# A convolution, attention and mixture-of-experts kernel: two normalisings and half of V's spreading moved from VectorE to ScalarE

## Chip, cores and metric

One NeuronCore of one Trainium2 chip. The metric is the device time of one execution in microseconds. PE is TensorE (PEld its weight loads), DVE VectorE, ACT ScalarE, POOL GpSimd, SP the engine that issues most DMAs.

## What is computed

Two layers on an input of 4 images, 256 channels, 64 x 64 points, all in f32. Layer 0 is a group norm, a deformable 3x3 convolution (18 offsets a point, bilinear sampling), a batch norm, a ReLU and a residual. Layer 1 takes the points as 4 x 4096 tokens of 256:

```python
t = t + attn(ln(t))      # windows of 64 tokens, 8 heads of 32, shifted by 32
t = t + moe(ln(t))       # 8 experts, the best 2 of each token

qkv = xw @ w_qkv.T + b_qkv
sim = einsum(q, k) * scale + rel_pos            # -inf where masked
out = einsum(softmax(sim), v) @ w_out.T + b_out

combine = zeros(N, E).at[rows, top2].set(rw)    # gates of the two best experts
out = tokens + sum_e combine[:, e:e+1] * (gelu(tokens @ w1[e] + b1[e]) @ w2[e] + b2[e])
```

`ln` is (t - mean) / sqrt(var + 1e-5) over the 256 channels of a token, without a scale or shift of its own. The weights of a softmax row sum to 1, so a bias on V may be added to the product of the softmax and V instead.

## The kernel before

`conv_stage` (L96) does layer 0 and leaves the convolution's raw output in DRAM. `token_stage` (L699) does the rest and is what the change touches.

The token stage works in tiles of 512 tokens (4 subtiles of 128), 8 to an image, 32 in all. `steps` (L933) unrolls 50 steps. Step `i` holds the attention of tile `i` (steps 0 to 31), one tile's worth of expert work (`expert_slot`, nine slots a step, steps 9 to 40) and the combining of results (steps 18 to 49). Each engine has its own program, written out by hand in its block; an engine runs it strictly in order and waits on semaphores. So the order of the work is the order of the calls in the five `step` functions (SP L1043, POOL L1131, ACT L1244, DVE L1558, PE L1768).

What a step of attention does for tile `i`, and for the tiles that it prepares:

- Softmax of tile `i` in two halves `v`: `score` (PE L1728), `shift` (DVE L1494: scale and bias L1500, row maximum L1502, *the subtraction* L1503), `exp_scores` (ACT L1219), `divide` (DVE L1505), `turn_probs` (PE), `keep_probs` (ACT).
- Tile `i+1`: its normalised rows `nrm` are turned (PE L1694), kept (`keep_normed`, ACT L1201) and multiplied into queries, keys and V. `keep_q`, `keep_k` and `keep_v` take these out of PSUM; keys and V are spread into zeroed tiles `kdiag` and `vdiag`, the keys half by ACT, half by DVE, V by DVE alone (L1464), which adds V's bias.
- The output: `att_t` (ACT L1284) keeps the product of softmax and V, PE multiplies it by `w_out` (L1827), and DVE adds it to the residual (`second_norm`, L1517) and takes statistics (`norm_stats`, L1431).
- The second normalising of tile `i` makes the tokens `ctok`. POOL makes the inverse root `ln_rs` of the variance (L1114), DVE normalises (L1441, L1444), PE turns the tokens (ahead of L1856), ACT keeps them, PE multiplies by the router's weights (L1866). POOL also adds the tokens to the residual, *first* (L1157), which SP stores.
- Routing of tile `i-1`: `take_logits`, `route`, and `places` (DVE L1325), a chain of some 17 small operations that gives each token its slot; *the sum into place* is its third (L1342). POOL then scatters the tokens to their slots (`scatter`, 8 indirect DMAs, L1102).
- Tile `i+2`: POOL adds input and convolution (`add_x`, L1095), PE turns it, ACT keeps it as `xt` (`keep_x`), DVE takes its statistics (`first_stats`), POOL its inverse root, DVE its normalised rows `nrm` (`first_norm`). POOL adds the output's bias to `xt` (`add_bo`, L1119) one step later.

`ln_stats`, `ln_mv`, `ln_var` and `ln_rs` are single buffers that both normalisings share. Combining (`com`) begins on DVE with a copy of the tile's gates, 128x8, into `cgate` (L1572), then *the comparison* (L1575) and three more small operations that make the indices by which POOL gathers results (L1144); later the gates scale the gathered rows (L1614, L1618).

The normalising before is, on DVE:

```python
for u in range(SUBS):
    last = dve.tensor_scalar(dst(u), rows[:, u, :], mv[:, u, 0:1], rs[:, u:u + 1],
                             ALU.subtract, ALU.mult)
last.then_inc(done, 1)
```

## Time and profile before

| | |
|---|---|
| Time, median of 3 runs | 4255.32 us (4238.94 to 4256.56) |
| Profiled execution: its own time | 4271.39 us |
| Its span, first to last instruction | 4269.5 us |
| Mean granted TensorE clock | 0.920 of full |
| Busy, PE / PEld | 3340.9 us (78%) / 2548.5 us (60%) |
| Busy, DVE | 2927.1 us (69%) |
| Busy, ACT | 1742.0 us (41%) |
| Busy, POOL | 2378.1 us (56%) |
| Mean DMA rate | 232 GB/s |

A busy share is an average over stages with different limits. The page's slices, each a fortieth of the span (107 us), tell the stages apart: the convolution fills the first 19, with DMA at 8 or 9 tenths, the token stage the rest. Idle time of an engine counts only where its work stands on the chain that ends the stage.

### The profile page before, as it was taken

The page shows a single profiled execution, that of the slowest core. Times are in us where ns is not written, and L with a number is a line of the kernel's source. Part 1 is how long each engine was busy: PE and PEld are TensorE (multiplying, and loading weights), DVE is VectorE, ACT ScalarE, POOL GpSimd, SP SyncE. Part 2 cuts the span into 40 slices and gives each one's busy share as a digit, 9 for nine tenths or more (in the row PEclk, how much of TensorE's full clock was granted, in tenths as well). Part 3 has the DMA queues.
Part 4 walks back from the last instruction along what each step waited for, and adds up shares of the span by engine and source line. Part 5 has one row for each costly group of instructions (what it writes and reads, how often), then busy time and mean ns, then how long its engine had stood idle before and what let it go on. Part 6 is the DMA issues. An engine that isn't in the chain of part 4 may idle for free.

```text
span 4269.5 us, 69598 instructions
## 1 busy us (share of the span) xinstructions
PE 3340.9 (78%) x21394; PEld 2548.5 (60%) x21394; DVE 2927.1 (69%) x7370; ACT 1742.0 (41%) x3521; POOL 2378.1 (56%) x1974
## 2 busy tenths in 40 slices
PE   5879877887779887877577769998988888886751
PEld 2655656566555666666355547776777666775540
DVE  3967878677876887887477777666777777752222
ACT  2544544444444554454223224444444444432320
POOL 2776778777886787876233343334344544433234
PEclk9999999999999999999787779999999999988985
DMA  6988998899889999897311124444555555456754
GB/s 234 355 321 317 371 360 320 313 354 379 334 295 338 357 355 348 345 357 299 101 50 50 50 78 139 141 140 135 162 164 162 172 167 169 149 179 203 213 175 141
DMA packets 454643, 991.94 MB, mean 232 GB/s; under 512 B 76340, under 2 KB 253940, under 8 KB 453128
## 3 DMA queue, kind: packets, MB, share of 16 engines
q0 software_dynamic: 192000, 675.39, 42.9%
q1 hardware_dynamic: 262280, 312.11, 23.1%
q8 instruction: 179, 2.93, 0.3%
q14 instruction: 184, 1.51, 0.1%
HBM read 825.79 MB, written 161.52 MB: 231 GB/s over the span
## 4 chain that ended last, share of the span: by engine, by line
PE 18%; DVE 12%; issue 8%; POOL 6%; ACT 3%; DMA 3%; SPq 2%; DVEq 0%; ACTq 0%; POOLq 0%
PE py L1680 4%; PE ph L1671 3%; DMA w<-in_w 2%; PE fa L1723 2%; POOL slots L1102 2%; PE ga L1827 2%; POOL got L1144 2%; DVE prob L1503 1%; PE ga L1814 1%; DVE ln_stats L1433 1%; PE fa L1705 1%; DVE top L1502 1%; DVE prob L1500 1%; PE pt L1654 1%; POOL ln_rs L1114 1%
## 5 line engine op out<-in xcount | busy, mean ns | idle before, releaser
L320 POOL DMA_INDIRECT rows<-table,idx_all x1152 | 1484.9, 1289 | 499.1 <-issue 271.8
L489 DVE SCALAR_TENSOR_TENSOR mixed_sb<-rows,wts_all,mixed_sb 128x256 f32<-128x256 f32 x3456 | 1405.2, 480 | 406.1 <-ACT mixed_sb L348 399.8
L651 PE MATMUL ps_conv<-sampled,weights 128*128 128x256 f32 x4608 | 1132.9, 390 | 1.9 <-ACT conv_sb L364 1.3
L651 PEld LDWEIGHTS ps_conv<-sampled,weights 128*128 128x128 f32 x4608 | 860.0, 197 | 105.1 <-issue 5.2
L348 ACT ACTIVATE mixed_sb<-rows,wts_all 128x256 f32<-128x256 f32 x1152 | 553.3, 504 | 528.7 <-DMA rows<-table,idx_all 518.8
L638 PE MATMUL ps_turn<-ident,mixed_sb 128*128 128x128 f32 x2304 | 388.8, 293 | 357.5 <-DVE mixed_sb L489 356.7
L638 PEld LDWEIGHTS ps_turn<-ident,mixed_sb 128*128 128x128 f32 x2304 | 259.2, 146 | 571.9 <-DVE mixed_sb L489 553.0
L1114 POOL TENSOR_TENSOR ln_rs<-ln_var,c_power 128x4 f32<-128x4 f32 x64 | 65.8, 1029 | 773.6 <-DVE ln_var L1439 773.1
L1144 POOL DMA_INDIRECT got<-results,cidx x256 | 254.1, 992 | 323.9 <-DVE cidx L1585 226.0
L1322 DVE TENSOR_TENSOR ys<-py,b 128x256 f32<-128x256 f32 x288 | 121.9, 423 | 434.8 <-PE py L1680 396.5
L1680 PE MATMUL py<-w,hid_t 128*128 x1152 | 318.8, 401 | 46.4 <-DVE ys L1322 38.8
L1671 PE MATMUL ph<-xs_t,w 128*128 128x128 f32 x2304 | 322.3, 285 | 39.3 <-ACT hid_t L1192 39.2
L355 ACT ACTIVATE sampled<-ps_turn 128x512 f32<-128x512 f32 x576 | 335.6, 583 | 32.3 <-PE ps_turn L638 31.9
L1102 POOL DMA_INDIRECT slots<-ctok,scat_idx x256 | 261.5, 1022 | 134.1 <-issue 73.3
L1671 PEld LDWEIGHTS ph<-xs_t,w 128*128 128x128 f32 x2304 | 294.4, 200 | 49.6 <-issue 49.6
L1705 PE MATMUL fa<-nrm_t,wqk 128*128 128x512 f32 x512 | 244.5, 622 | 49.6 <-ACT nrm_t L1203 34.5
L1680 PEld LDWEIGHTS py<-w,hid_t 128*128 128x128 f32 x1152 | 206.3, 200 | 75.0 <-issue 56.6
L1192 ACT ACTIVATE hid_t<-ph,b 128x128 f32<-128x128 f32 x576 | 180.4, 363 | 162.0 <-PE ph L1671 143.2
L1184 ACT ACTIVATE xs_t<-pt 128x256 f32<-128x256 f32 x288 | 110.0, 382 | 292.6 <-PE pt L1654 291.9
L334 ACT ACTIVATE tok<-ps_tok 128x512 f32<-128x512 f32 x119 | 71.0, 596 | 310.1 <-PE ps_tok L600 306.4
L1705 PEld LDWEIGHTS fa<-nrm_t,wqk 128*128 128x128 f32 x512 | 97.5, 197 | 163.3 <-issue 97.8
L1654 PE MATMUL pt<-ident,xs 128*128 128x128 f32 x576 | 122.3, 296 | 84.9 <-DMA w<-in_w 72.3
(188 smaller groups left out, 4402.9 us busy)
## 6 DMA issues: line engine op xcount, KB each, us to landing
w<-in_w SPq DMA_DIRECT2D x288, 256.0 KB
xs<-slots SPq DMA_DIRECT2D x288, 128.0 KB
results<-ys SPq DMA_DIRECT2D x288, 128.0 KB, 3.0
table<-tok SPq DMA_DIRECT2D x68, 512.0 KB, 8.5
rows<-table,idx_all POOLq DMA_INDIRECT x1152, 6.7
raw<-in_x SPq DMA_DIRECT2D x8, 2048.0 KB, 15.4
conv_raw<-conv_sb SPq DMA_DIRECT2D x32, 512.0 KB, 7.6
firsts<-first SPq DMA_DIRECT2D x32, 512.0 KB, 2.7
```

What stands on the lines that cost most here:

```text
L320: pool.indirect_dma_start(rows[:, g % RING, :], None, tables[b], bass.IndirectOffsetOnAxis(idx_all[:, par, r, j, q, t:t + 1], 0))\
L348: act.activation(mixed_sb[:, g % (2 * MIX), :], rows[:, g % RING, 0:C], ACT.Copy, scale=wts_all[:, par, r, j, q, t, 0:1]).then_inc(scaled, 1)
L355: act.activation(sampled[:, pair % FILES, :, :].rearrange("p h n -> p (h n)"), ps_turn[:, pair % MIX, :], ACT.Copy).then_inc(filed, 1)
L489: ins = dve.scalar_tensor_tensor(mixed_sb[:, g % (2 * MIX), :], rows[:, g % RING, corner * C:(corner + 1) * C], wts_all[:, par, r, j, q, t ...
L638: last = pe.matmul(ps_turn[:, pair % MIX, at:at + P], mixed_sb[:, g % (2 * MIX), h * P:(h + 1) * P], ident[:, :], is_transpose=True, start ...
L651: last = pe.matmul(ps_conv[:, m, 0:STEP], weights[:, t, h, m * P:(m + 1) * P], sampled[:, pair % FILES, h, :], start=(t == 0 and h == 0), ...
L1102: pool.indirect_dma_start(slots, bass.IndirectOffsetOnAxis(scat_idx[:, par, k, u:u + 1], 0), tok[:, par, u, :], None).then_inc(scattered[p ...
L1144: pool.indirect_dma_start(got[:, k, u, :], None, results[c // IMG_CHUNKS % KEPT], bass.IndirectOffsetOnAxis(cidx[:, par, k * SUBS + u:k * ...
L1192: last = act.activation(hid_t[:, (par + t + 1) % 2, f, :], ph[:, f * P:(f + 1) * P], ACT.Gelu, bias=b1[:, e, f:f + 1])
L1671: last = pe.matmul(ph[:, f * P:(f + 1) * P], w1[:, r, h, f * P:(f + 1) * P], xs_t[:, (par + t + 1) % 2, h, :], start=(h == 0), stop=(h == ...
L1680: last = pe.matmul(py[:, 0:C], hid_t[:, (par + t) % 2, f, :], w2[:, f, e, :], start=(f == 0), stop=(f == HALVES - 1))
L1705: last = pe.matmul(fa[:, n, :], wqk[:, h, cols], nrm_t[:, h, :], start=(h == 0), stop=(h == HALVES - 1))
```

## The change

Five edits, all in the token stage.

1. Both normalisings go from DVE to ACT. An activation computes `scale * in + bias`, so POOL, which made the inverse root `rs`, now also makes `moved` = 0 - mean * rs, in two more operations on 128x4, each of which waits for the one ahead of it through a semaphore. ACT then makes four activations on 128x256.
2. The first normalising of tile `i+1` is made at the start of step `i` on ACT, ahead of `keep_normed`; before, DVE made it at the end of the step ahead. The second is made on ACT after the combine's output copies and ahead of `keep_x`. As `ln_mv` is shared, DVE waits for the second normalising before it takes the statistics of tile `i+2`.
3. V is spread half by ACT (windows 0 to 3), half by DVE, as plain copies.
4. V's bias is added when ACT keeps the attention's product (`att_t`), in two halves, with the bias as an operand per partition. It is loaded by one DMA instead of two.
5. The copy of the gates goes; the gates are read in `gate_hist`, where routing stored them.

```diff
             def inverse_root(nth, j):
 
                 pool.wait_ge(var_ready[nth], j + 1)
-                pool.tensor_tensor(rs[:, :], var[:, :], power[:, :], ALU.pow).then_inc(rs_ready[nth], 1)
+                pool.tensor_tensor(rs[:, :], var[:, :], power[:, :], ALU.pow).then_inc(rs_taken, 1)
+                pool.wait_ge(rs_taken, 2 * (pool_roots[0] + 1) - 1)
+                pool.tensor_tensor(moved[:, :], mv[:, :, 0], rs[:, :], ALU.mult).then_inc(rs_taken, 1)
+                pool.wait_ge(rs_taken, 2 * (pool_roots[0] + 1))
+                pool.tensor_tensor(moved[:, :], zero[:, 0:SUBS], moved[:, :], ALU.subtract).then_inc(rs_ready[nth], 1)
+                pool_roots[0] += 1
...
+            def normalize(nth, j, rows, dst, done):
+                act.wait_ge(rs_ready[nth], j + 1)
+                for u in range(SUBS):
+                    last = act.activation(dst(u), rows[:, u, :], ACT.Identity,
+                                          bias=moved[:, u:u + 1], scale=rs[:, u:u + 1])
+                last.then_inc(done, 1)
+
+            def first_norm(j):
+                at_least(act, n1_turned, j)
+                normalize(0, j, xt, lambda u: nrm[:, u, :], n1_ready)
...
+            def keep_v(j):
+                act.wait_ge(v_ready, j + 1)
+                for h in range(2):
+                    rows = slice(64 * h, 64 * h + 64)
+                    last = act.activation(vdiag[rows, 0:4, :, HD * h:HD * h + HD],
+                                          fa[rows, 0, :].rearrange("p (w g d) -> p w g d", w=4, d=HD), ACT.Copy)
+                last.then_inc(v_kept_act, 1)
...
                 if front:
+                    first_norm(i + 1)
                     keep_normed(i + 1)
...
-                    act.activation(att_t[:, :, :].rearrange("p h n -> p (h n)"), ga_all, ACT.Copy).then_inc(att_kept, 1)
+                    for h in range(HALVES):
+                        last = act.activation(att_t[:, h, :], ga[:, h, :], ACT.Identity, bias=bv[:, h:h + 1])
+                    last.then_inc(att_kept, 1)
                 slot(4)
                 slot(5)
+                if front:
+                    keep_v(i + 1)
                 slot(6)
...
+                if att:
+                    at_least(act, scattered[par], i // 2 * SCATTER)
+                    normalize(1, i, res[:, par, :, :], lambda u: tok[:, par, u, :], n2_ready)
                 if att and has_input(i):
                     keep_x(i + 2)
...
-                    for bank in range(2):
-                        ws = slice(4 * bank, 4 * bank + 4)
-                        last = dve.tensor_tensor(
-                            vdiag[rows, ws, :, HD * h:HD * h + HD],
-                            fa[rows, bank, :].rearrange("p (w g d) -> p w g d", w=4, d=HD),
-                            bv[rows, :].rearrange("p (g d) -> p g d", d=HD).unsqueeze(1)
-                            .broadcast_to([64, 4, PAIRS, HD]), ALU.add)
-                last.then_inc(v_kept, 1)
+                    last = dve.tensor_copy(vdiag[rows, 4:8, :, HD * h:HD * h + HD],
+                                           fa[rows, 1, :].rearrange("p (w g d) -> p w g d", w=4, d=HD))
+                last.then_inc(v_kept_dve, 1)
...
-                    dve.tensor_copy(cgate[:, par, :], gate_hist[:, which, :])
-
...
-                        dve.scalar_tensor_tensor(acc[:, u, :], got[:, 0, u, :], cgate[:, par, u:u + 1], acc[:, u, :],
+                        dve.scalar_tensor_tensor(acc[:, u, :], got[:, 0, u, :], gate_hist[:, c, u:u + 1], acc[:, u, :],
...
-                    at_least(dve, scattered[par], i // 2 * SCATTER)
-                    normalize(1, i, res[:, par, :, :], lambda u: tok[:, par, u, :], n2_ready)
                     border.end()
...
                 if att and has_input(i):
+                    dve.wait_ge(n2_ready, i + 1)
                     first_stats(i + 2)
-                if att and has_input(i):
-                    first_norm(i + 2)
```

How this moves the instructions at three places of a step with experts and combining; the lines before are those of the kernel before, the others those of the changed one.

POOL, from the second root to `add_bo`, before (`ln_rs` is the root, `first` the sum that is stored, `slots` the scatter, `res` the output's bias):

```order
L1114 TENSOR_TENSOR ln_rs<-ln_var,c_power 128x4 [waits var_ready2]
L1157 TENSOR_TENSOR first<-res,ctok 128x1024 [waits first_out,n2_ready]
L1114 TENSOR_TENSOR ln_rs<-ln_var,c_power 128x4 [waits var_ready1]
L1102 DMA slots<-ctok,scat_idx 67584x256 [waits placed]
L1102 DMA slots<-ctok,scat_idx 67584x256 x7
L1119 TENSOR_TENSOR res<-xt,bo 128x256 [waits n1_ready]
L1119 TENSOR_TENSOR res<-xt,bo 128x256 x3
```

and after the change:

```order
L1117 TENSOR_TENSOR ln_rs<-ln_var,c_power 128x4 [waits var_ready2]
L1119 TENSOR_TENSOR ln_moved<-ln_mv,ln_rs 128x4 [waits rs_taken]
L1121 TENSOR_TENSOR ln_moved<-c_zero,ln_moved 128x4 [waits rs_taken]
L1165 TENSOR_TENSOR first<-res,ctok 128x1024 [waits first_out,n2_ready]
L1117 TENSOR_TENSOR ln_rs<-ln_var,c_power 128x4 [waits var_ready1]
L1119 TENSOR_TENSOR ln_moved<-ln_mv,ln_rs 128x4 [waits rs_taken]
L1121 TENSOR_TENSOR ln_moved<-c_zero,ln_moved 128x4 [waits rs_taken]
L1103 DMA slots<-ctok,scat_idx 67584x256 [waits placed]
L1103 DMA slots<-ctok,scat_idx 67584x256 x7
L1127 TENSOR_TENSOR res<-xt,bo 128x256 [waits n1_ready]
L1127 TENSOR_TENSOR res<-xt,bo 128x256 x3
```

Each root is followed by two more operations that wait on `rs_taken`; `first` and the scatter stand behind them.

ACT, from the last hidden layer of a step to the first exponential of the next, before (`nrm_t` keeps the turned rows of the next tile):

```order
L1192 ACTIVATE hid_t<-ph,b 128x128
L1203 ACTIVATE nrm_t<-fa 128x1024 [waits n1_turned]
L1221 ACT_TABLE_LOAD
L1221 ACTIVATE prob<-prob 128x1024 [waits shifted]
L1230 ACTIVATE rexp<-rexp 128x32 [waits route_in]
```

and after:

```order
L1200 ACTIVATE hid_t<-ph,b 128x128
L1212 ACTIVATE nrm<-xt,ln_moved,ln_rs 128x256 [waits rs_ready1,n1_turned]
L1212 ACTIVATE nrm<-xt,ln_moved,ln_rs 128x256 x3
L1222 ACTIVATE nrm_t<-fa 128x1024 [waits n1_turned]
L1248 ACT_TABLE_LOAD
L1248 ACTIVATE prob<-prob 128x1024 [waits shifted]
```

The first normalising stands ahead of the copy of the turned rows and of the table load for the exponential.

DVE, from the variance of the second normalising to the routing, before (`ys` are expert outputs, `place` begins the routing):

```order
L1439 TENSOR_SCALAR ln_var<-ln_mv 128x4 [waits back_order]
L1322 REGISTER_ALU [waits ys_out1,y_ready]
L1322 REGISTER_ALU
L1322 ISA
L1322 TENSOR_TENSOR ys<-py,b 128x256
L1444 TENSOR_SCALAR ctok<-res,ln_mv,ln_rs 128x256 [waits rs_ready2,scattered1]
L1444 TENSOR_SCALAR ctok<-res,ln_mv,ln_rs 128x256 x3
L1322 REGISTER_ALU [waits ys_out2,y_ready]
L1322 REGISTER_ALU
L1322 ISA
L1322 TENSOR_TENSOR ys<-py,b 128x256
L1340 TENSOR_TENSOR place<-pf,filled 128x32 [waits ranked]
```

and after:

```order
L1476 TENSOR_SCALAR ln_var<-ln_mv 128x4 [waits back_order]
L1359 REGISTER_ALU [waits ys_out1,y_ready]
L1359 REGISTER_ALU
L1359 ISA
L1359 TENSOR_TENSOR ys<-py,b 128x256
L1359 REGISTER_ALU [waits ys_out2,y_ready]
L1359 REGISTER_ALU
L1359 ISA
L1359 TENSOR_TENSOR ys<-py,b 128x256
L1377 TENSOR_TENSOR place<-pf,filled 128x32 [waits ranked]
```

The normalising is gone between the expert outputs; the routing follows them directly.

## Rows read from the trace of the kernel before

**Rows 1.** Windows on the add of L1517, by stage: us, VectorE busy (x).

```profile
2114.00:2508.00 394.00, 9.80 (x8) 0.79 0.16 52
2508.00:3008.00 500.00, 11.02 (x9) 0.96 0.44 135
3008.00:3753.00 745.00, 15.92 (x13) 0.96 0.54 164
```

**Rows 2.** TensorE timeline, step of B: start us, us, work [idle before, releaser].

```profile
2807.80 2.00 PE L1733 MATMUL ga<-kdiag,qt 128*64 128x256 f32 x16
...
2821.04 1.13 PE L1671 MATMUL ph<-xs_t,w 128*128 128x128 f32 x8 [0.24 <-ACT hid_t L1192]
```

**Rows 3.** Timeline of POOL, the same step: root and `first`.

```profile
2790.13 1.04 POOL L1114 TENSOR_TENSOR ln_rs<-ln_var,c_power 128x4 f32<-128x4 f32 x1 [26.02 <-DVE ln_var L1439]
2792.74 2.36 POOL L1157 TENSOR_TENSOR first<-res,ctok 128x1024 f32<-128x1024 f32 x1 [1.57 <-DVE ctok L1444]
```

**Rows 4.** Timeline of VectorE, the same step.

```profile
2791.28 1.38 DVE L1444 TENSOR_SCALAR ctok<-res,ln_mv,ln_rs 128x256 f32<-128x256 f32 x4 [0.28 <-POOL ln_rs L1114]
...
2794.59 0.55 DVE L1342 TENSOR_TENSOR place<-place,region 128x32 f32<-128x32 f32 x1
...
2800.32 1.59 DVE L1444 TENSOR_SCALAR nrm<-xt,ln_mv,ln_rs 128x256 f32<-128x256 f32 x4 [1.13 <-POOL ln_rs L1114]
...
2809.76 1.28 DVE L1500 SCALAR_TENSOR_TENSOR prob<-ga,bias 128x512 f32<-128x512 f32 x2
```

**Rows 5.** Timeline of ScalarE, the same step.

```profile
2803.09 1.02 ACT L1203 ACTIVATE nrm_t<-fa 128x1024 f32<-128x1024 f32 x1 [5.92 <-PE fa L1654]
2804.13 1.28 ACT L1221 ACT_TABLE_LOAD   x1
2805.99 1.06 ACT L1221 ACTIVATE prob<-prob 128x1024 f32<-128x1024 f32 x1 [0.57 <-DVE prob L1503]
...
2807.07 1.50 ACT L1175 ACTIVATE yl<-yl,bn_shift,bn_scale 128x512 f32<-128x512 f32 x2
```

**Rows 6.** Timeline of POOL, a step of C: `first` and `add_x`.

```profile
3243.27 2.35 POOL L1157 TENSOR_TENSOR first<-res,ctok 128x1024 f32<-128x1024 f32 x1 [1.57 <-DVE ctok L1444]
...
3265.32 2.34 POOL L1095 TENSOR_TENSOR xl<-xl,yl 128x1024 f32<-128x1024 f32 x1
```

**Rows 7.** Timeline of VectorE, the same step of C.

```profile
3245.78 0.18 DVE L1342 TENSOR_TENSOR place<-place,region 128x32 f32<-128x32 f32 x1
...
3264.69 3.00 DVE L1572 COPY cgate<-gate_hist 128x8 f32<-128x8 f32 x1
3267.60 0.21 DVE L1575 TENSOR_TENSOR region_of<-row_hist,region 128x64 f32<-128x64 f32 x1
```

**Rows 8.** Groups by line, 3008:3753: xcount | busy us, mean ns | idle.

```profile
L1572 DVE COPY cgate<-gate_hist 128x8 f32<-128x8 f32 x13 | 25.3, 1945 | 0.0
```

**Rows 9.** Timeline of all engines, a step of A: `first` and the sum.

```profile
2266.67 2.34 POOL L1157 TENSOR_TENSOR first<-res,ctok 128x1024 f32<-128x1024 f32 x1 [1.58 <-DVE ctok L1444]
...
2266.80 2.26 DVE L1342 TENSOR_TENSOR place<-place,region 128x32 f32<-128x32 f32 x1
```

**Rows 10.** All engines, 28 us earlier: `add_x`, key products, the subtraction.

```profile
2238.35 2.34 POOL L1095 TENSOR_TENSOR xl<-xl,yl 128x1024 f32<-128x1024 f32 x1
...
2238.64 3.70 PE L1705 MATMUL fa<-nrm_t,wqk 128*128 128x512 f32 x8 [1.42 <-ACT qt L1209]
...
2239.24 2.54 DVE L1503 TENSOR_TENSOR prob<-prob,top 128x1024 f32<-128x1024 f32 x1
```

**Rows 11.** Groups by line, the token stage.

```profile
L1226 ACT ACTIVATE prob_t<-ga 128x512 f32<-128x512 f32 x128 | 71.1, 597 | 53.0 <-PE ga L1654 52.6
...
L1126 POOL TENSOR_TENSOR bias<-bias 128x512 f32<-128x512 f32 x1 | 1.3, 1267 | 6.3 <-ACT bias L1237 6.3
```

**Rows 12.** Timeline of TensorE, A: tokens turned, router's product.

```profile
2266.64 1.97 PE L1654 MATMUL ga<-ident,ctok 128*128 128x128 f32 x8 [3.55 <-DVE ctok L1444]
2271.20 3.55 PE L1866 MATMUL pf<-wr,tok_t 128*128 128x8 f32 x16 [2.59 <-DVE scat_idx L1358]
```

More of the change, by code:

```diff
@@ L753, in token_stage @@
         bqk = sb("bqk", [P, 4])
-        bv = sb("bv", [P, P])
+        bv = sb("bv", [P, HALVES])
         bo = sb("bo", [P, C])
@@ L785, in token_stage @@
         rs = sb("ln_rs", [P, SUBS])
+        moved = sb("ln_moved", [P, SUBS])
         top = sb("top", [P, SUBS * HEADS])
@@ L867, in token_stage @@
         rs_ready = [sem(f"rs_ready{n}") for n in (1, 2)]
+        rs_taken = sem("rs_taken")
         n1_ready = sem("n1_ready")
@@ L877, in token_stage @@
         v_ready = sem("v_ready")
-        v_kept = sem("v_kept")
+        v_kept_act = sem("v_kept_act")
+        v_kept_dve = sem("v_kept_dve")
         scored = sem("scored")
@@ L1233, in _ @@
             keep_x(0)
+            first_norm(0)
             keep_normed(0)
@@ L1241, in _ @@
             keep_k(0)
+            keep_v(0)
             keep_x(1)
@@ L1439, in norm_stats @@
                 dve.tensor_scalar(var[:, :], mv[:, :, 1], LN_EPS, None, ALU.add).then_inc(var_ready[nth], 1)
-            def normalize(nth, j, rows, dst, done):
-                dve.wait_ge(rs_ready[nth], j + 1)
-                for u in range(SUBS):
-                    last = dve.tensor_scalar(dst(u), rows[:, u, :], mv[:, u, 0:1], rs[:, u:u + 1],
-                                             ALU.subtract, ALU.mult)
-                last.then_inc(done, 1)
             def first_stats(j):
@@ L1482, in _ @@
             keep_v(0)
+            dve.wait_ge(n1_ready, 1)
             first_stats(1)
-            first_norm(1)
             GROUP = 2 * HEADS
@@ L1686, in turn_x @@
                 pe.wait_ge(summed, j + 1)
-                at_least(pe, v_kept, j)
+                at_least(pe, v_kept_act, j)
+                at_least(pe, v_kept_dve, j)
                 for u in range(SUBS):
@@ L1808, in step @@
                     pe.wait_ge(p_kept, (i + 1) * SUBS)
-                    pe.wait_ge(v_kept, i + 1)
+                    pe.wait_ge(v_kept_act, i + 1)
+                    pe.wait_ge(v_kept_dve, i + 1)
                     for w in range(WINS):
```

14 lines of the change are left out of this document (5 added, 9 removed).

## Prediction

> **What bounds the kernel now.** The page's slices come first: the convolution fills the first 19 of 40 and the token stage follows. The change touches nothing ahead of that, so only the token stage is read. The windows on the residual add, which runs once in a token step, cut it up [rows 1]: 394 us hold 8 steps of attention alone (49 us each), 500 us hold 9 steps in which experts run too, 745 us hold 13 in which results are combined as well. I call them A, B and C. After C no normalising is left. In each stage I followed the engines' timelines in one plain step to see which wait ends last.
>
> *B.* Half of a step is dense work of TensorE, which begins when ScalarE's hidden layer and key copies release it at 2821.04 [rows 2]. In the other half the work passes from hand to hand: statistics on VectorE, a root on POOL, VectorE's normalising, TensorE's turn, ScalarE's copy, the query products, the second score, VectorE's softmax shift. Three details decide. POOL's `first` runs 2.36 us from 2792.74 [rows 3]; the route's two-input sum into `place`, begun at 2794.59, ends only when `first` does, at 2795.1, though it is short [rows 4]. The same sum takes 0.18 in C, where `first` is over before it begins [rows 6, 7], and 2.26 in A, where the two begin together [rows 9]. And the second score ends at 2809.80, just as VectorE is ready for it [rows 2, 4].
>
> *C.* The copy of the combine gates (128x8) takes 3.00 us and ends at 3267.69; POOL's `add_x` ends at 3267.66 [rows 6, 7]. The copy waits for POOL; it does not work for 3 us. Over the 13 steps its mean is 1.9 [rows 8]: eight look so, and in three others the softmax's subtraction is the one caught. So POOL's string (root, scatter, `add_bo`, `add_x`) sets C's pace.
>
> *A.* The subtraction is caught behind `add_x` here: it takes 2.54 us from 2239.24, and `add_x` ends at 2240.69 [rows 10].
>
> **The change, part by part.** Times are those of one profiled execution, 4271.4 us, 16 us above the median of 4255.3; the difference is then laid on the median.
>
> *ScalarE's price.* Two activations on 128x512 with a scale and a bias per partition take 1.50, 0.75 each in series. A 128x512 copy takes 0.60 and a 128x1024 one 1.02 [rows 5, 11], so 256 elements are worth 0.21. Four activations on 128x256 come to 4 x 0.54, about 2.1 us, against VectorE's 1.38 and 1.59 [rows 4]. No row holds that very form; between these neighbours I allow 1.9 to 2.4.
>
> *POOL's two more operations on 128x4.* No row shows them. POOL's two-input operation takes 1.27 on 512 elements [rows 11] and 2.36 on 1024 [rows 3], so 1.09 for 512 and some 0.2 that is fixed. Each also waits for the one ahead: POOL's root ends at 2791.17 and VectorE starts at 2791.28 [rows 3, 4], a handing over of 0.11. That gives 2 x 0.31, about 0.6 us. Bounds: the handing over alone, 0.2, or as dear as the root, 2 x (1.04 + 0.11) = 2.3. I take 0.6, since a product and a difference are nearest to the add rows, not to a power.
>
> *Second normalising.* Tokens are ready later by 0.6 + (2.1 - 1.38) = 1.3 us. TensorE does not notice: it turns them behind other work. POOL's `first` notices, since it waits for them. It ends at 2796.4 in B instead of 2795.1, and the sum into `place` with it: 1.3 later. In C `first` ends at 3246.9 instead of 3245.62, and the sum, which ended at 3245.96, now falls into it: 1.0 later. Behind the sum in VectorE's queue stand the rest of the routing, the next tile's statistics and so the next root; for the routing wait the router's product and the next score on TensorE, and POOL's scatter.
>
> The Trainium skill, page "SBUF — State Buffer", section "Who interferes with whom", says that a VectorE instruction with two SBUF inputs and a GpSimd instruction that reads SBUF contend for one port, and that the one that comes second blocks fully. By that rule the sum waits as above, and without such a lock this term would be nothing and the total +6 instead of +28 us; the three lengths of the sum, 0.18, 0.55 and 2.26, agree with the rule.
>
> *First normalising, B.* The root starts 1.3 later and takes 0.6 more; ScalarE's 2.1 replaces VectorE's 1.59, 0.5 more. TensorE's turn moves by 2.4, and with it ScalarE's copy, the query products and the second score, which ends at 2812.2 instead of 2809.80. ScalarE's table load of 1.28 stands behind the copy [rows 5], so the first exponential starts at 2804.11 + 2.4 + 1.28 = 2807.8 instead of 2805.99. The second half of the shift, 0.64, ends at 2812.85 instead of 2811.04 [rows 4]. A step of B grows by 1.8: **9 x 1.8 = +16 us**.
>
> *First normalising, C.* POOL's string starts 1.0 later and its root takes 0.6 more, so `add_x` ends 1.6 later. The gate copy is gone, but the next VectorE instruction compares two SBUF tiles [rows 7], as the sum adds two, and takes over the wait; the copy's own 0.1 is saved. That is +1.5 a step: **13 x 1.5 = +19 us**. The later score is covered by the 2.9 us that VectorE stands waiting there; were that cover gone, C would pay B's 1.8.
>
> *A.* Routing no longer waits for the normalising and for `first`, so the statistics of the next tile begin as soon as ScalarE has kept that tile, some 2.1 us earlier; less the 0.6 of the root, `add_x` ends about 1.5 earlier. The router's product, which followed routing at 2271.20, now follows the tokens: they are turned from 2268.0 (1.97 us) and copied (1.02), which gives 2271.0 [rows 9, 12]. The caught subtraction loses up to 1.3, but the key products end at 2242.34 [rows 10] and hold back ScalarE's key copies, so half of it counts: 0.9 a step with the 0.2, **8 x 0.9 = -7 us**; -12 if it counts in full, nothing if POOL's pair costs its upper bound.
>
> *Costed at nothing.* Half of V on ScalarE and the bias at the attention's output (two halves instead of one piece, 0.2 more): TensorE's V and output products cover both; without them a step would pay some 0.2. One load fewer on SP. The gate copies of the tail, 0.1 each: -1. The two normalisings ahead of the loop: +1.
>
> The sum is 16 + 19 - 7 - 1 + 1, **+28 us**: 4299 on the profiled execution, **4283** on the median.
>
> **Rivals.**
> 1. *The shadow of `first` is not passed on*; B and C pay only the root or ScalarE. For it: some routing may slip in before `first` starts. Against it: the three lengths of the sum. 9 x 0.6 + 13 x 0.6 - 7 = +6: 4261.
> 2. *The gate copy's 3 us vanish.* Place: the front of C's combine. It decides from the point at which the comparison that follows need not wait for `add_x`. Then C gains some 1.6 a step, until the key copies hold it: 16 - 13 x 1.6 - 7 = -12: 4243, not slower. For it: the comparison takes 0.21 now [rows 7]. Against it: the copy ahead of it has done the waiting, and the sum and the subtraction, with two SBUF inputs too, do wait.
> 3. *VectorE was the bound, and its relief counts.* If the 1.59 of normalising comes off each of 22 steps of B and C: 22 x -1.59 = -35: 4220. For it: VectorE stands on the chain there. Against it: the work stays on the chain, on a slower engine. The Trainium skill, page "Perfetto Trace Analysis", section "Optimizing Scalar/DVE Operations", says that moving work from a saturated DVE to Scalar may make sense; by it this rival would be the outcome.
> 4. *POOL's small operations cost as much as its root.* 1.7 us more in each pair that lies on the path, two in a step of B and C and one in A: 1.7 x 52 = +88 on top of the +28: 4371.
>
> **How the numbers follow.** Forecast 0.56, rivals 0.20, 0.07, 0.10, 0.07. With POOL's pair between 0.2 and 1.2 us, 52 such pairs, the forecast's own range is +7 to +59, 4262 to 4314. Half a per cent, 21 us, is about what a measurement of this kernel can tell from no change. Slower by more: rival 4 and most of the forecast, 0.57. Within it: rivals 1 and 2 and the low end of the forecast, 0.31. Faster by more: rival 3 and a little of rival 2, 0.12. The range that holds 8 in 10 leaves out rival 4 and most of rival 3 and allows for the spread of the runs: 4225 to 4330.
>
> **What would show it.** Right: the sum into `place` near 1.9 us in B and 1.2 in C; the comparison taking some 2.9 where the copy did; four ScalarE activations of 2.1 together; POOL's pair at 0.6; plain steps longer by 1.8 in B and 1.5 in C and shorter by 0.9 in A. Wrong: steps of B and C unchanged or shorter; the comparison short while `add_x` runs; a pair well under 0.3 or over 1.2; TensorE or SP waiting at a place that is not named here.

## The result, and the profile after

The changed kernel takes **4293.03 us** (median of 4 runs, 4289.08 to 4316.58) against 4252.18 for the kernel before on the same chip: ratio **1.0113**, interval 1.0069 to 1.0156, so slower by over half a per cent. The profiled executions differ by less (4289.1 and 4271.4 us), because the convolution, which the change doesn't touch, happened to be 33 us shorter in the one of after. So what follows compares token stages alone, from the start of one residual add to that of a later one. Such a sum over a stage moves by a few us with where its borders fall.

**By stage.** Windows on the residual add, now L1538, cut as in [rows 1]: us, VectorE busy, granted TensorE clock, DMA share, GB/s.

```profile
2081.00:2471.00 390.00, 9.80 (x8) 0.82 0.16 54
2471.00:3001.50 530.50, 11.03 (x9) 0.91 0.41 126
3001.50:3768.00 766.50, 15.93 (x13) 0.94 0.53 159
```

From add to add, the 8 steps of A went from 400.6 to 389.7 us, the 9 of B from 492.8 to 530.7, the 13 of C from 745.5 to 766.4: -11, **+38** and +21. The clock fell where it had stood at 0.96, in B most.

**A plain step of B.** Timeline of all engines of after, the piece that answers to [rows 2 to 5].

```profile
2767.84 1.04 POOL L1117 TENSOR_TENSOR ln_rs<-ln_var,c_power 128x4 f32<-128x4 f32 x1 [30.01 <-DVE ln_var L1476]
2768.96 0.20 POOL L1119 TENSOR_TENSOR ln_moved<-ln_mv,ln_rs 128x4 f32<-128x4 f32 x1
2769.24 0.20 POOL L1121 TENSOR_TENSOR ln_moved<-c_zero,ln_moved 128x4 f32<-128x4 f32 x1
2769.53 2.07 ACT L1212 ACTIVATE ctok<-res,ln_moved,ln_rs 128x256 f32<-128x256 f32 x4 [3.21 <-POOL ln_moved L1121]
2771.68 2.35 POOL L1165 TENSOR_TENSOR first<-res,ctok 128x1024 f32<-128x1024 f32 x1 [2.25 <-ACT ctok L1212]
2771.95 2.14 DVE L1379 TENSOR_TENSOR place<-place,region 128x32 f32<-128x32 f32 x1
...
2779.89 2.08 ACT L1212 ACTIVATE nrm<-xt,ln_moved,ln_rs 128x256 f32<-128x256 f32 x4 [4.42 <-POOL ln_moved L1121]
2782.01 1.09 PE L1669 MATMUL fa<-ident,nrm 128*128 128x128 f32 x8 [1.93 <-ACT nrm L1212]
2784.18 1.28 ACT L1248 ACT_TABLE_LOAD   x1
2784.22 5.30 PE L1721 MATMUL fa<-nrm_t,wqk 128*128 128x512 f32 x8 [1.11 <-ACT nrm_t L1222]
```

Much is as priced: four activations take 2.07 and 2.08, POOL's pair 0.20 each and ends 0.56 behind the root (2769.44 against 2768.88), and the sum into `place` (L1379) running until `first` ends. Two rows are not. TensorE stands 1.93 us ahead of the turning (0.83 in the same step before), and the query products behind it take 5.30 us instead of 3.70. The clock explains the 5.30; windows on TensorE, same step:

```profile
2782.00:2784.20 2.20, 1.09 (x8) 0.97 0.88 304
2784.20:2789.50 5.30, 5.28 (x10) 0.69 0.83 281
```

A granted 0.69 is a mixture of the two levels, 2.4 and 1.2 GHz. In after the query products take 5.1 to 6.7 us in 6 of 9 steps of B and 8 of 13 of C; before, in none and 3.

**A step of C**, timeline of after, beside [rows 6, 7].

```profile
3184.66 1.12 DVE L1379 TENSOR_TENSOR place<-place,region 128x32 f32<-128x32 f32 x1
...
3204.95 0.75 DVE L1594 TENSOR_TENSOR region_of<-row_hist,region 128x64 f32<-128x64 f32 x1
...
3206.67 2.63 DVE L1604 TENSOR_TENSOR cidx<-row_hist,shift_by 128x8 int32<-128x8 f32 x1
3206.94 2.34 POOL L1096 TENSOR_TENSOR xl<-xl,yl 128x1024 f32<-128x1024 f32 x1
```

The copy's wait for `add_x` is not gone; here it is the index subtraction, three instructions on, that ends with `add_x`. The comparison waits only 0.75.

**A step of A**, beside [rows 9, 10]: the sum no longer falls into `first`, and the caught subtraction takes 1.92 instead of 2.54 or 3.38.

```profile
2228.70 0.19 DVE L1379 TENSOR_TENSOR place<-place,region 128x32 f32<-128x32 f32 x1
2230.26 2.08 ACT L1212 ACTIVATE ctok<-res,ln_moved,ln_rs 128x256 f32<-128x256 f32 x4 [7.63 <-POOL ln_moved L1121]
...
2232.41 2.35 POOL L1165 TENSOR_TENSOR first<-res,ctok 128x1024 f32<-128x1024 f32 x1 [2.25 <-ACT ctok L1212]
...
2251.87 2.34 POOL L1096 TENSOR_TENSOR xl<-xl,yl 128x1024 f32<-128x1024 f32 x1
...
2253.37 1.92 DVE L1524 TENSOR_TENSOR prob<-prob,top 128x1024 f32<-128x1024 f32 x1
```

### The profile page after: what moved, and what is told of

It reads as the page before. It is cut to its first block, busy times and chain, and to the rows that moved or that the text cites. A ratio compares the mean times of both kernels' runs of the same rounds, so it can differ in the third digit from the quotient of the medians.

```text
span 4287.2 us, 69787 instructions
## 1 busy us (share of the span) xinstructions
PE 3373.7 (79%) x21394; PEld 2560.6 (60%) x21394; DVE 2794.1 (65%) x7018; ACT 1911.0 (45%) x3873; POOL 2378.1 (55%) x2102
## 4 chain that ended last, share of the span: by engine, by line
PE 26%; DVE 9%; ACT 6%; POOL 4%; issue 4%; DMA 3%; SPq 2%; ACTq 0%; DVEq 0%; POOLq 0%
PE fa L1721 4%; PE py L1695 4%; PE ph L1686 3%; PE fa L1739 3%; PE ga L1844 2%; PE ga L1749 2%; DMA w<-in_w 2%; PE ga L1831 2%; PE fa L1669 1%; POOL got L1152 1%; ACT kdiag L1235 1%; PE ga L1669 1%; DVE ln_stats L1470 1%; ACT nrm L1212 1%; PE pt L1669 1%
## 5 line engine op out<-in xcount | busy, mean ns | idle before, releaser
L320 POOL DMA_INDIRECT rows<-table,idx_all x1152 | 1450.6, 1259 | 498.1 <-issue 266.6
L1103 POOL DMA_INDIRECT slots<-ctok,scat_idx x256 | 274.8, 1073 | 139.0 <-issue 72.7
L1721 PE MATMUL fa<-nrm_t,wqk 128*128 128x512 f32 x512 | 270.2, 677 | 49.7 <-ACT nrm_t L1222 34.5
L1721 PEld LDWEIGHTS fa<-nrm_t,wqk 128*128 128x128 f32 x512 | 107.2, 217 | 181.1 <-issue 113.5
```

The lines of the kernel that those rows point to most:

```text
L320: pool.indirect_dma_start(rows[:, g % RING, :], None, tables[b], bass.IndirectOffsetOnAxis(idx_all[:, par, r, j, q, t:t + 1], 0))\
L1103: pool.indirect_dma_start(slots, bass.IndirectOffsetOnAxis(scat_idx[:, par, k, u:u + 1], 0), tok[:, par, u, :], None).then_inc(scattered[p ...
L1721: last = pe.matmul(fa[:, n, :], wqk[:, h, cols], nrm_t[:, h, :], start=(h == 0), stop=(h == HALVES - 1))
```

## The experiments

The theory after this reading: the loss is the later token rows (shadow of `first`, POOL's pair, the slower ScalarE) plus a fall of TensorE's clock that the longer wait brings. The rivals: the gate copy, V's part or POOL's pair by itself. The table has each run's median, its ratio to the kernel before (with its interval), the change of A, B and C in us against the trace of before (one execution each, first add to first add of the next stage), and in how many of the 22 steps of B and C the query products took over 4.5 us.

The runs were made on several chips, on which the kernel before took 4240.8 to 4252.9 us. So kernels are compared by ratio and by stage; an expectation in us is read as its difference from the kernel that it starts from. By its ratio, and by its three stages together, the changed kernel loses some 48 us.

| kernel | median us | ratio | A | B | C | slow |
|---|---|---|---|---|---|---|
| changed | 4293.0 | 1.0113 (1.0069 to 1.0156) | -11 | +38 | +21 | 14 |
| gate copy back | 4306.3 | 1.0144 (1.0118 to 1.0170) | -10 | +38 | +29 | 13 |
| V back | 4292.8 | 1.0123 (1.0091 to 1.0154) | -10 | +31 | +23 | 13 |
| first normalising back | 4262.2 | 1.0049 (1.0032 to 1.0066) | -12 | +18 | +12 | 1 |
| second normalising back | 4285.3 | 1.0090 (1.0066 to 1.0114) | -1 | +22 | +17 | 19 |
| changed, TensorE kept busy | 4298.2 | 1.0118 (1.0099 to 1.0137) | -11 | +30 | +30 | 0 |
| first back, `first` cut | 4245.9 | 0.9995 (0.9980 to 1.0010) | -10 | +2 | +14 | 0 |
| before + POOL's pair | 4280.1 | 1.0071 (1.0050 to 1.0093) | +6 | +22 | +11 | 6 |
| before, gates where stored | 4241.0 | 0.9988 (0.9974 to 1.0002) | 0 | +4 | -1 | 5 |
| ScalarE in A alone | 4240.9 | 0.9979 (0.9965 to 0.9993) | -10 | +4 | +1 | 3 |
| the same, TensorE kept busy | 4252.2 | 0.9991 (0.9978 to 1.0004) | -10 | +7 | +11 | 1 |
| changed, `add_x` cut | 4271.4 | 1.0047 (1.0029 to 1.0064) | -12 | +22 | +5 | 10 |
| first back, `first` in pieces | 4264.1 | 1.0042 (1.0021 to 1.0063) | -10 | +22 | +9 | 5 |

The kernel before stands at 0, 0 and 0, with 3 slow steps.

### One part undone at a time

**The gate copy back.**

```diff
+                    dve.tensor_copy(cgate[:, par, :], gate_hist[:, which, :])
...
-                        dve.scalar_tensor_tensor(acc[:, u, :], got[:, 0, u, :], gate_hist[:, c, u:u + 1], acc[:, u, :],
+                        dve.scalar_tensor_tensor(acc[:, u, :], got[:, 0, u, :], cgate[:, par, u:u + 1], acc[:, u, :],
```

> The changed kernel with the copy of the combine gates put back on VectorE; all else as changed. Theory (the loss comes from the two normalisings alone; the wait for POOL's add_x only moved from the copy to the index subtraction): 4293 us, within 8, and in the 13 steps with combine the copy takes 2 to 3 us again and the index subtraction under 0.3. Rival (the removed copy gave its 3 us back in these steps and something else cost more): 13 x 2 to 3 us longer, 4320 to 4330.

4306.3 us, and the interval overlaps that of the changed kernel: no difference that the times show. In the trace C is 8 us longer with the copy than without it, far from the rival's 26 to 39, so the theory holds in the main. One detail missed: the copy takes 0.70 at most and the index subtraction still 2.63, in 5 steps. Timeline of this kernel, a step of C:

```profile
3313.02 3.87 POOL L1128 TENSOR_TENSOR res<-xt,bo 128x256 f32<-128x256 f32 x4
...
3314.80 0.69 DVE L1594 COPY cgate<-gate_hist 128x8 f32<-128x8 f32 x1
...
3316.58 2.63 DVE L1606 TENSOR_TENSOR cidx<-row_hist,shift_by 128x8 int32<-128x8 f32 x1
3316.85 2.33 POOL L1097 TENSOR_TENSOR xl<-xl,yl 128x1024 f32<-128x1024 f32 x1
```

What waits for `add_x` is no matter of the instruction, but of which one VectorE has reached when the last piece of `add_bo` runs.

**V back.**

```diff
-                    for h in range(HALVES):
-                        last = act.activation(att_t[:, h, :], ga[:, h, :], ACT.Identity, bias=bv[:, h:h + 1])
-                    last.then_inc(att_kept, 1)
+                    act.activation(att_t[:, :, :].rearrange("p h n -> p (h n)"), ga_all, ACT.Copy).then_inc(att_kept, 1)
...
-                if front:
-                    keep_v(i + 1)
```

(with VectorE's four additions and the load of its bias as before)

> The changed kernel with V's spreading, with its bias, all on VectorE again and the attention's output copied by one ScalarE instruction without a bias; all else as changed. Theory: V's part is off the chain, 4293 us, within 8. Rival (the spreading and the two bias activations on ScalarE delay the chain by about 1 us in each of 30 steps): 4260 to 4270.

4292.8: the intervals show neither a cost nor a gain of V's part, and the rival's 23 to 33 us lie outside them.

**The first normalising back on VectorE.**

```diff
                 if front:
-                    first_norm(i + 1)
                     keep_normed(i + 1)
...
                     first_stats(i + 2)
+                    first_norm(i + 2)
```

> The changed kernel with the first normalising back on VectorE, behind the first statistics (so POOL's extra pair is made for the second alone); the second stays on ScalarE. Theory: the query products follow the normalised rows closer, the drop of TensorE's clock in them goes in most steps with experts (3.70 us each instead of 5.1 to 6.7), while POOL's sum `first` still shadows the sum into place (1.9 us in steps with experts): 4293 minus 9 x 2.5 and 13 x 0.5, about 4265; the 11 us that the steps with attention alone had won go in part. Rival 1 (all of the loss is the late tokens of the second normalising): 4290 to 4305. Rival 2 (all of it is the first): 4245 to 4255.

4262.2 us. By the ratios, 1.0113 and 1.0049, some 27 of the 48 us go, by the stages 30; the theory had 28. Timeline, a plain step of B:

```profile
2759.09 2.14 DVE L1380 TENSOR_TENSOR place<-place,region 128x32 f32<-128x32 f32 x1
...
2766.41 1.60 DVE L1482 TENSOR_SCALAR nrm<-xt,ln_mv,ln_rs 128x256 f32<-128x256 f32 x4 [1.13 <-POOL ln_rs L1118]
2768.06 1.09 PE L1682 MATMUL fa<-ident,nrm 128*128 128x128 f32 x8 [0.84 <-DVE nrm L1482]
...
2770.27 3.70 PE L1734 MATMUL fa<-nrm_t,wqk 128*128 128x512 f32 x8 [1.11 <-ACT nrm_t L1225]
```

The shadow of `first` is as in after, but TensorE stands 0.84 us, and the clock holds in all steps but one.

**The second normalising back on VectorE.**

```diff
-                if att:
-                    at_least(act, scattered[par], i // 2 * SCATTER)
-                    normalize(1, i, res[:, par, :, :], lambda u: tok[:, par, u, :], n2_ready)
...
+                    at_least(dve, scattered[par], i // 2 * SCATTER)
+                    normalize(1, i, res[:, par, :, :], lambda u: tok[:, par, u, :], n2_ready)
```

> The changed kernel with the second normalising back on VectorE; the first stays on ScalarE with POOL's extra pair. Theory: the tokens are ready 1.3 + 0.6 us earlier in each step, the sum into place is shadowed for 0.2 to 0.6 us instead of 1.1 to 2.1, TensorE's idling before the query products is shorter by about as much but not gone, and the clock drops in some of them: 4293 minus 9 x 2 and 13 x 1, about 4262. Rival 1 (the late tokens alone are the loss): 4245 to 4252. Rival 2 (the first alone): 4285 to 4295.

4285.3 us: this was expected at 4262, and the value is that of the rival by which the first normalising is the loss. It is not all of it: with the second alone on ScalarE (the run before) 21 us were lost, with the first alone, here, 38, and with both 48, so the two losses overlap. A's gain goes (-1), so it came from the second one. In B and C the tokens are as early as before, but TensorE still stands 1.92 us in most steps and the clock falls in 19 of 22. I had taken the wait to come from the late tokens; it is as much longer as POOL's pair (0.56) and ScalarE's 2.08 for VectorE's 1.59 make it, behind the first statistics.

### The suspected costs by themselves

**TensorE kept busy in the changed kernel.**

```diff
+                if front and exp:
+                    pe.wait_ge(x_kept, i + 2)
+                    for n in range(12):
+                        turn(fa[:, n // 4 % 2, n % 4 * P:(n % 4 + 1) * P], ident[:, :])
                 if front:
                     turn_normed(i + 1)
```

> The changed kernel with 12 transposes of the identity added on TensorE ahead of the turning of the normalised rows, in the steps with experts (their products are overwritten; 12 of them take about as long as TensorE stood there). Theory (the clock fell in the query products because TensorE stood 1.9 + 1.1 us ahead of them): the query products are back to 3.70 us in most of these steps and the time falls by some 15 x 2 us, to about 4262. Rival (the clock follows something else, such as the load of the step): the products stay at 5.1 to 6.7 us and the time at 4290 to 4300.

The products were back to 3.70 us in all 22 steps, and the time did not move: 4298.2, ratio 1.0118. (The profiled execution, 4267.7, is the shortest of seven, with a convolution 54 us shorter than in the profile of before; its three stages are 49 us longer than there, in the changed kernel 48.) Timelines of a step of B and one of C:

```profile
2702.08 1.53 PE L1669 MATMUL fa<-ident 128*128 128x128 f32 x12
2704.08 1.09 PE L1669 MATMUL fa<-ident,nrm 128*128 128x128 f32 x8 [0.47 <-ACT nrm L1212]
2706.28 3.70 PE L1721 MATMUL fa<-nrm_t,wqk 128*128 128x512 f32 x8 [1.11 <-ACT nrm_t L1222]
...
2717.29 2.34 POOL L1096 TENSOR_TENSOR xl<-xl,yl 128x1024 f32<-128x1024 f32 x1
2718.03 2.68 DVE L1531 TENSOR_TENSOR prob<-prob,inverse 128x1024 f32<-128x1024 f32 x1
...
3181.08 2.64 DVE L1604 TENSOR_TENSOR cidx<-row_hist,shift_by 128x8 int32<-128x8 f32 x1
3181.36 2.33 POOL L1096 TENSOR_TENSOR xl<-xl,yl 128x1024 f32<-128x1024 f32 x1
```

With the products on time, VectorE is where `add_x` begins: the softmax's product takes 2.68 instead of 1.22 in 4 of 9 steps of B, and the index subtraction 2.6 us in 8 of 13 steps of C instead of 3. So the idle time made the clock fall, but the clock alone is not the loss. While the products were late, VectorE came when `add_x` was over; each hid the other.

**POOL's pair alone, in the kernel before.**

```diff
-                pool.tensor_tensor(rs[:, :], var[:, :], power[:, :], ALU.pow).then_inc(rs_ready[nth], 1)
+                pool.tensor_tensor(rs[:, :], var[:, :], power[:, :], ALU.pow).then_inc(rs_taken, 1)
+                pool.wait_ge(rs_taken, 2 * (pool_roots[0] + 1) - 1)
+                pool.tensor_tensor(moved[:, :], mv[:, :, 0], rs[:, :], ALU.mult).then_inc(rs_taken, 1)
+                pool.wait_ge(rs_taken, 2 * (pool_roots[0] + 1))
+                pool.tensor_tensor(moved[:, :], zero[:, 0:SUBS], moved[:, :], ALU.subtract).then_inc(rs_ready[nth], 1)
```

> The kernel before with POOL's two extra small operations (product and negation) behind each root, nothing else changed; their result is not used. Theory (0.56 us for each pair, on the way from the statistics to the normalised rows, twice in a step): 4241 plus 22 x 0.56 for the second normalising, 4253, or up to 4268 if the first one's is passed on as well. Rival 1 (each small operation costs what the root costs, 1.03 us): plus 22 x 2 x 2, 4330. Rival 2 (hidden): 4241, within 6.

4280.1, by ratio 21 to 40 us over the kernel before: at the upper end of the theory's 12 to 27 or above it, far below the rival's 89. A pair of 0.56 us makes the rows 1.1 us late in a step, and that is not all; timeline, a step of B:

```profile
2751.70 1.09 PE L1663 MATMUL fa<-ident,nrm 128*128 128x128 f32 x8 [1.36 <-DVE nrm L1453]
2753.90 5.40 PE L1714 MATMUL fa<-nrm_t,wqk 128*128 128x512 f32 x8 [1.11 <-ACT nrm_t L1212]
...
2763.16 2.34 POOL L1097 TENSOR_TENSOR xl<-xl,yl 128x1024 f32<-128x1024 f32 x1
...
2763.24 3.35 DVE L1512 TENSOR_TENSOR prob<-prob,top 128x1024 f32<-128x1024 f32 x1
```

TensorE stands 1.36 us, the clock falls in the products, the shift comes later, and its subtraction meets `add_x`: such steps of B are 4 to 5 us longer, the others 0.4 to 1.6.

**`first` cut from 1024 to 16 elements**, on the kernel with the first normalising back.

```diff
+                    n = SUBS * C if i == 0 else 16
-                    pool.tensor_tensor(first[:, :], res[:, par, :, :].rearrange("p u c -> p (u c)"),
+                    pool.tensor_tensor(first[:, 0:n], res[:, par, :, :].rearrange("p u c -> p (u c)")[:, 0:n],
```

> The kernel of the third experiment (first normalising on VectorE, second on ScalarE: 4262 us, its query products at full clock) with POOL's sum `first` cut from 1024 to 16 elements a partition from the second step on; the rest of what it stores is left out, so the output that it feeds is not the reference's. Theory (the sum into place waits in the shadow of `first`, 1.9 us in the steps with experts and 1.1 in those with combine, and it lies on the way to the scatter and the next products): 4262 minus 9 x 1.7 and 13 x 0.9, about 4235. Rival (the shadow is passed on to nobody): 4262, within 8. `first` may also lie on POOL's own way to the next root (2.2 us of it in each step): then 4262 minus 30 x 2.2, about 4195.

4245.9. By the ratios, 1.0049 and 0.9995, `first` gave 23 us, near the theory's 27; the stages, of one execution each, give 13 and say where. B loses 16 us against the kernel it was made from, the 9 x 1.7 that the shadow was priced at. C gives nothing. There the rows are earlier too, but in the second half of the step a hidden product now takes 1.9 us or more in 8 of 13 steps, against 2 in the kernel it was made from, and in seven of the eight TensorE stood some 3 us shortly before. That the wait alone brings this is not shown: the kernel it was made from has four such waits in C and one such fall. Timeline of TensorE:

```profile
3192.67 1.06 PE L1700 MATMUL ph<-xs_t,w 128*128 128x128 f32 x8
3196.78 1.12 PE L1709 MATMUL py<-w,hid_t 128*128 x4 [3.06 <-DVE ys L1361]
...
3199.51 1.91 PE L1700 MATMUL ph<-xs_t,w 128*128 128x128 f32 x8
```

The hidden products of 1.06 us take 1.91, at a granted clock of 0.50.

**The gates read where stored, alone, in the kernel before.**

```diff
-                    dve.tensor_copy(cgate[:, par, :], gate_hist[:, which, :])
...
-                        dve.scalar_tensor_tensor(acc[:, u, :], got[:, 0, u, :], cgate[:, par, u:u + 1], acc[:, u, :],
+                        dve.scalar_tensor_tensor(acc[:, u, :], got[:, 0, u, :], gate_hist[:, c, u:u + 1], acc[:, u, :],
```

> The kernel before with the combine gates read where they are stored, so without the copy of them on VectorE; nothing else changed. Theory (the wait for add_x moves to another instruction of VectorE's short chain of index operations): 4241, within 6. Rival (the copy's 3 us go with it in the 10 steps in which it waited): 4210 to 4215.

4241.0, ratio 0.9988 with 1 inside its interval: the theory. Here the comparison does take the wait over, 3.04 us in 7 of 13 steps. Timeline:

```profile
3234.13 3.81 POOL L1118 TENSOR_TENSOR res<-xt,bo 128x256 f32<-128x256 f32 x4
3237.28 3.04 DVE L1573 TENSOR_TENSOR region_of<-row_hist,region 128x64 f32<-128x64 f32 x1
3237.90 2.33 POOL L1094 TENSOR_TENSOR xl<-xl,yl 128x1024 f32<-128x1024 f32 x1
```

**`add_x` cut to 8 of 1024 elements**, in the changed kernel.

```diff
+                n = CHUNK if i < 2 else 4
-                pool.tensor_tensor(xl[:, par, :, :], xl[:, par, :, :], yl[:, par, :, :], ALU.add).then_inc(summed, 1)
+                pool.tensor_tensor(xl[:, par, :, 0:n], xl[:, par, :, 0:n], yl[:, par, :, 0:n], ALU.add).then_inc(summed, 1)
```

> The changed kernel with POOL's add_x cut from 512 to 4 columns of each half from the third tile on, so the rest of the convolution's branch is not added to the input; all else as changed. Theory (the clock and the late rows set the pace; add_x costs only where it catches an instruction of VectorE): the index subtraction takes 0.17 in all steps with combine instead of 2.63 in three of them, and the softmax's subtraction 1.23 in the steps with attention alone: 4293 minus 5 x 2 and 8 x 0.3, about 4280. Rival (POOL's string up to the end of add_x sets the pace of the steps with combine, as the prediction has it): 13 x 2.3 us less there, about 4260.

4271.4, half-way between the two. No index subtraction takes over 0.33 us now, and C gives 16 us, 1.2 a step: more than the catches that the theory counted, half of what a string of POOL would give that sets the pace. B gives 16 us too, which neither foretold; the clock falls in 2 of its steps instead of 6, and in three steps the softmax's subtraction, caught behind `add_x` before (2.57 to 3.09 us), takes 1.45 at most, some 4.5 us together. What links the clock to `add_x` is open.

### Versions meant to be faster

**The second normalising on ScalarE in steps without experts alone**, all else on VectorE, the gates read where stored.

```diff
+                if att and not exp:
+                    at_least(act, scattered[par], i // 2 * SCATTER)
+                    normalize(1, i, res[:, par, :, :], lambda u: tok[:, par, u, :], n2_ready)
...
-                if att:
+                if att and exp:
                     at_least(dve, scattered[par], i // 2 * SCATTER)
                     normalize(1, i, res[:, par, :, :], lambda u: tok[:, par, u, :], n2_ready)
```

> The kernel before with the gates read where they are stored, and with the second normalising on ScalarE (with POOL's pair) in the 9 steps without experts alone; in all later steps, and for the first normalising everywhere, VectorE as before. Theory (the second normalising on ScalarE is what made the steps with attention alone shorter, since VectorE's sum into place no longer waits behind it and `first`): those 8 steps take 1.4 to 2.0 us less each, the others what they took: 4245 minus 11, about 4234, ratio 0.997. Rival (their gain came from the first normalising or from V): 4245.

4240.9, ratio 0.9979 (0.9965 to 0.9993): it beats both kernels, by little, and the gates alone (0.9988) by less than the intervals can tell. A keeps its 10 us; the first step with experts gives 3.5 of them back.

**The same with TensorE kept busy** by 5 transposes in the steps of B and C (the edit shown above, with 5 for 12).

> The kernel of the run beside it (second normalising on ScalarE in the steps without experts, gates read where stored) with 5 transposes of the identity on TensorE ahead of the turning of the normalised rows in the steps with experts. Theory: TensorE's clock holds in the query products of all steps (5 steps of the gates-alone run had 5.3 to 5.4 us there instead of 3.70): another 5 x 1.5 to 2.7 us, about 4224. Rival (what the products gain is lost again, to POOL's add_x catching VectorE or to the clock falling later in the step): as the run beside it, 4234.

4252.2, above the run beside it (intervals overlapping), and the rival's way. The query products are slow in 1 step, but in 7 of 13 steps of C the clock now falls at the hidden products in mid-step, as with `first` cut; C loses 10 us.

**`first` in four pieces**, on the kernel with the first normalising back.

```diff
-                    pool.tensor_tensor(first[:, :], res[:, par, :, :].rearrange("p u c -> p (u c)"),
-                                       tok[:, par, :, :].rearrange("p u c -> p (u c)"), ALU.add)\
-                        .then_inc(first_ready, 1)
+                    for u in range(SUBS):
+                        last = pool.tensor_tensor(first[:, u * C:(u + 1) * C], res[:, par, u, :], tok[:, par, u, :], ALU.add)
+                    last.then_inc(first_ready, 1)
```

> The kernel of the third experiment (first normalising on VectorE, second on ScalarE, 4262 us, ratio 1.005) with POOL's sum `first` made in four pieces of 256 elements instead of one of 1024; all is computed. Theory (the sum into place waits only for the piece that runs, as VectorE's instructions get in between the pieces of add_bo): it takes 0.5 to 0.8 us instead of 2.1 in the steps with experts and 1.1 in those with combine, the statistics behind it start as much earlier: 4262 minus 9 x 1.3 and 13 x 0.5, about 4244, ratio 1.000 to 1.001; if the steps with combine give theirs back to a fall of TensorE's clock later in the step, as they did with `first` cut, about 4250. Rival (VectorE waits for all four pieces, 0.5 us more than for the one): 4268.

4264.1, ratio 1.0042 after 1.0049: no gain, though the sum behaves as foretold. Timeline, a step of B:

```profile
2710.14 2.78 POOL L1169 TENSOR_TENSOR first<-res,ctok 128x256 f32<-128x256 f32 x4 [2.25 <-ACT ctok L1215]
2710.39 0.52 DVE L1380 TENSOR_TENSOR place<-place,region 128x32 f32<-128x32 f32 x1
2710.95 0.65 DVE L1381 TENSOR_TENSOR place<-place,sel 128x32 f32<-128x32 f32 x1
...
2711.95 0.33 DVE L1385 TENSOR_TENSOR is_high<-place,high 128x32 f32<-128x32 f32 x1
2712.20 0.73 DVE L1386 TENSOR_TENSOR both<-both,high 128x4 f32<-128x4 f32 x1
```

The sum takes 0.52 instead of 2.14, but three instructions behind it wait for the next pieces, so the statistics start 0.44 us earlier and not 1.3. And in 5 steps the clock fell in the query products, against 1.

## Why the prediction was right or wrong

*Forecast and rivals.* It said slower, 4283, by 28 us; measured are 41 by the medians, some 48 by the ratio 1.0113 and the stages. A, B and C were foretold at -7, +16 and +19 and came at -11, +38 and +21. Rival 2 (the copy's 3 us vanish) fell with the gates alone, 0.9988; rival 4 with POOL's rows of 0.20; rival 3 (VectorE the bound, its relief counts) with B and C. The page of the Trainium skill that was named there, "Perfetto Trace Analysis", section "Optimizing Scalar/DVE Operations", speaks of a saturated DVE; at 69% busy VectorE was not that in this trace. Rival 1 (the shadow of `first` not passed on) is wrong in B, where cutting `first` gave 16 us; in C, where it gave nothing but brought falls of the clock, it is not settled.

*Prices.* ScalarE's activations, 2.1 foretold, 2.07 to 2.08; POOL's pair, 0.6, measured 0.56; the sum into `place` 1.9 in B and 1.2 in C, measured 2.14 and 1.12; in A it fell out of the shadow as argued.

*B, the term that was mis-sized: 9 x 1.8.* The turn's delay of 2.4 was right. In the profile with TensorE kept busy, ScalarE's copy of the turned rows stands 2.3 us later in most plain steps than before, and the shift ends 1.5 to 1.7 later, near the prediction's 1.8. What failed first is the step between: the query products were moved with their 3.70 us unchanged. TensorE's wait ahead of them grew from 0.83 to 1.93, which the prediction could have read off as the same 1.1 us (0.6 for the pair, 0.5 for ScalarE) that it had just added, and the clock fell: 1.6 to 3 us more in 6 of 9 steps. Undoing the first normalising took 20 us off B and 9 off C.

Full clock alone would not have brought the forecast: with the products at 3.70 us in all steps B was still 30 us longer, where 16 were foretold. Of the other 14, some 7 are softmax instructions that the later work brought to where `add_x` runs (four products of 2.7 us instead of 1.22, a subtraction of 2.86 instead of 1.59), and 4 the first step with experts (see A). The prediction had put both at nothing.

*C, the right sum by other ways.* 13 x 1.5 was foretold, 1.6 a step came; that they agree is luck in part. For the comparison did not take the copy's wait over, as was said: it takes 0.75 or 0.21, and only twice 3.06. That a short comparison would be a sign against it, the prediction itself had listed. The wait fell on the index subtraction in three steps; in 8 of the 13 the clock fell in the query products, VectorE came later, and in six of these the index chain met no `add_x` at all. The comparison takes the wait when nothing else has moved, which the gates alone show. And POOL's string sets C's pace by half at most: without `add_x` C gave 1.2 a step, not 2.3.

*A.* -0.9 a step was foretold, -1.4 came; the cause, the second normalising out of routing's way, is shown by the run that changes this alone (-10) and the one that undoes it (-1). What is left of the catch costs little: without `add_x` the subtraction takes 1.23 instead of 1.92, and A gives under 1 us more in its 8 steps. Not foretold: the first step with experts is 3.5 to 5.6 us longer in every run whose second normalising is ScalarE's in A, and 1.1 to 1.6 in the others, so some 2 to 4 of A's 11 us go there. The trace shows why. Ahead of that step's second root POOL issues a scatter and eight more indirect DMAs, which write zero rows, so the tokens come late in either kernel. ScalarE's copy of the next tile (`xt`), begun 2.1 us after the residual add in the kernel before, now stands behind the normalising in ScalarE's queue, and the statistics wait for it: they begin 15.95 us after the add (2471.30 here) instead of 12.29. Timeline of after:

```profile
2484.03 2.07 ACT L1212 ACTIVATE ctok<-res,ln_moved,ln_rs 128x256 f32<-128x256 f32 x4 [17.96 <-POOL ln_moved L1121]
2486.13 1.03 ACT L1207 ACTIVATE xt<-fa 128x1024 f32<-128x1024 f32 x1
...
2487.26 1.40 DVE L1470 BATCH_NORM_STATS2 ln_stats<-xt 128x6 f32<-128x256 f32 x4 [12.54 <-ACT xt L1207]
```

*Nothing for V and the copy.* No run shows either to be wrong: with V back the ratio is 1.0123, with the copy back 1.0144, and both intervals overlap that of the change.

## What to carry to other kernels

Work that is moved off a busy engine must be counted at the place where its result is awaited: here the chain took the slower engine and two small helpers in full, and the relieved engine, at 69 and then 65% busy, had nothing to do with the freed time. When a term delays an engine's input, read off how long that engine now stands, and whether a trace has stretches at the lower clock behind waits of that length: its next products may not cost what they did. And with two delays that hide each other (late products, a sum on another engine that catches whatever meets it), removing one shows the other: try them together, and stage by stage.

## What the runs showed of the hardware

*The clock behind a wait.* Over the fourteen profiles and the steps of B and C behind the first, TensorE stood under 0.4 us ahead of the turning 116 times, and the query products then never took over 4.5 us; it stood over 0.9 us 95 times, and they did so 75 times; in between, 18 of 83 times. Half of the 20 exceptions are in one run: with POOL's pair alone TensorE stood 0.99 to 1.39 us in 15 steps, and the products kept their 3.70 us in ten. So the length of the wait does not decide by itself. Where such a stretch falls decides its price: the kernel before has one in mid-step in C as well (0.55 for 3.7 us in one step, the work behind it waiting for another engine anyway), as windows on TensorE there show:

```profile
3213.42:3217.12 3.70, 3.56 (x14) 0.55 0.72 213
3217.12:3219.62 2.50, 1.11 (x11) 1.00 0.43 119
```

*VectorE between POOL's sums.* An instruction of VectorE that meets one of `add_bo`'s earlier pieces takes 0.75 us at most and gets in ahead of the next; one that meets the last piece waits through `add_x` as well (2.62 to 3.06 us, each time that `add_x` at full size followed), whether a copy, a comparison or a subtraction. The Trainium skill, page "SBUF — State Buffer", section "Who interferes with whom", says that the ports which VectorE shares with GpSimd are an exclusive lock; the pieces here agree, and the 3.04 us show that the turn between two of POOL's instructions is not always VectorE's.
